# A graph network on one core: tiles of gathered rows kept in a ring in the first two passes, and read by VectorE at slots known at run time

## The diff under test

A tile is fetched once, 665 gathers in place of 704, into a ring of 32 tile slots; GpSimd waits itself for the tiles of the group before and counts them in `landed`. In the sum pass VectorE copies the eight rows of a group from the tile slots to where TensorE read them before; in the MLP pass it adds each row of the group from its tile slot, eight instructions in place of one. The slots, and the tiles needed, come from tables in SBUF which VectorE loads to registers. ScalarE copies no indices in these passes. The preparation computes the tables, and the order of indices by step is stored and brought back for the later passes. The units of the MLP pass that lay beside the rows in `GT` now work in `acc`.

```diff
+        def fetch_tiles(eng, table, over):
+            tables_stored(eng)
+            to = by_tiles(table.shape[1])[1]
+
+            def has_landed(n):
+                eng.wait_ge(*ring_tiles[n % RING](n // RING, min(G, T - n * G) - 1))
+                eng.sem_inc(landed.sem, 1)
+
+            for n in range(NT):
+                k = n % RING
+                if n >= RING:
+                    eng.wait_ge(*over(loaded(eng, "over", tiles_over, n - RING, 1, NG - 1, for_waits=True)[0]))
+                    apart(eng)
+                for t in range(n * G, min(n * G + G, T)):
+                    eng.indirect_dma_start(
+                        out=to[:, t % (RING * G), :], out_offset=None, in_=table,
+                        in_offset=bass.IndirectOffsetOnAxis(ap=srcT[:, t:t + 1], axis=0),
+                    ).then_inc(ring_tiles[k].sem, 16)
+                    if t % G == G // 2 and n:
+                        has_landed(n - 1)
+            if T % G <= G // 2:
+                has_landed(NT - 2)
+            has_landed(NT - 1)
+
+        def landed_steps(eng, p, of):
+            ring = by_tiles(D)[1]
+            last = isinstance(p.g, int) and p.g == NG - 1
+            at = loaded(eng, "slots", slots_of_steps, p.g, G, RING * G - 1)
+            need = loaded(eng, "need", tiles_needed, p.g, 2, NT - 1, for_waits=True)
+            parts = [(0, G // 2, need[0]), (G // 2, G, need[1])]
...
+            for a, z, group in parts:
+                eng.wait_ge(*landed(group))
+                for j in range(a, z):
+                    ins = of(j, ring[:, bass.ds(at[j], 1), :].rearrange("p o w -> p (o w)"))
+            return ins
...
 # sum_pass: GpSimd, ScalarE, VectorE (after add_group), TensorE
-                    fetch_groups(eng, NG, table, sums)
+                    fetch_tiles(eng, table, copied)
-                        if p.has(RING):
-                            copy_index(eng, p.plus(RING))
+                        if p.has(0):
+                            eng.wait_ge(*sums(p.g - RING))
+                            landed_steps(eng, p, lambda j, rows: eng.tensor_copy(by_tiles(D)[0][:, p.k, j, :], rows)).then_inc(copied.sem, 1)
-                            eng.wait_ge(*ring_rows[p.k](p.i))
+                            eng.wait_ge(*copied(p.g))
...
 # mlp_pass: GpSimd, SyncE, ScalarE, VectorE
-                    fetch_groups(eng, NG, table, prodded)
+                    fetch_tiles(eng, table, prodded)
+                    eng.wait_ge(*landed(NT - 1))
+                    eng.dma_start(srcT[:, :], src_steps).then_inc(src_loaded, 16)
-                        if p.has(RING):
-                            copy_index(eng, p.plus(RING))
-                            eng.wait_ge(*ring_rows[a.k](a.i))
                             eng.wait_ge(*toedge(a.g))
                             eng.wait_ge(*values(a.g - 1))
-                            eng.tensor_tensor(prod[:, :, :], psD[:, :, :], GT[:, a.k, :, 0:D], ALU.add).then_inc(prodded.sem, 1)
+                            landed_steps(eng, a, lambda j, rows: eng.tensor_tensor(prod[:, j, :], psD[:, j, :], rows, ALU.add))\
+                                .then_inc(prodded.sem, 1)
```

More of the change, by code:

```diff
@@ L50, in has, with sweep @@
         return not isinstance(self.g, int) or 0 <= self.g + d < self.n
-def sweep(eng, n, turn, early=0, late=0):
+def sweep(eng, n, turn, early=0, late=0, tail=0):
     head = -(-late // RING) if late else 1
-    last = (n - early) // RING
+    last = (n - max(early, tail)) // RING
     for p in range(-early, head * RING):
@@ L76, in program @@
     SP_ = SC * P
+    NT = -(-T // G)
     FULL, REST = N // P, N % P
@@ L83, in program @@
     assert D == P and NB % G == 0 and REST and NG * G == STEPS and NG % RING == 0
+    assert NT % RING == 0 and T % G == 1 and NT + RING <= NG
     first_drams = {h: nc.dram_tensor(f"first_dram{h}", [SP_ * h, P], F32, kind="Internal").ap()
@@ L90, in program @@
     block_dram = nc.dram_tensor("block_dram", [SP_], I32, kind="Internal").ap()
+    src_steps = nc.dram_tensor("src_steps", [P, SP_], I32, kind="Internal").ap()
     tables = [nc.dram_tensor(f"table{i}", [NP, w], F32, kind="Internal").ap()
@@ L121, in program @@
         identb = sb("identb", [P, P], BF16)
-        iota = sb("iota", [P, P])
         stageD = sb("stageD", [P, 2, G, 3 * HEADS1], BF16)
         zerob = sb("zerob", [1, 512], BF16)
-        GT = sb("GT", [P, RING, G, 2 * D])
+        rows_of_edges = sb("rows_of_edges", [P, RING * G * 2 * D + HEADS1 + G * D])
+        flatG = rows_of_edges[:, 0:RING * G * 2 * D]
+        GT = flatG.rearrange("p (r g w) -> p r g w", r=RING, g=G)
+        prod = rows_of_edges[:, RING * G * 2 * D + HEADS1:].rearrange("p (g e) -> p g e", g=G)
+        slots_of_steps = sb("slots_of_steps", [1, SP_], I32)
+        tiles_needed = sb("tiles_needed", [1, NG * 2 + 1], I32)
+        tiles_over = sb("tiles_over", [1, NT - RING], I32)
         consts = sb("consts", [P, 4, 1])
@@ L136, in program @@
         V = sb("V", [P, 2, G, DH])
-        prod = sb("prod", [P, G, D])
         lg = sb("lg", [P, 2, G * HEADS1])
@@ L164, in top, with by_tiles @@
             return ap.bitcast(BF16)[..., 1::2]
+        def by_tiles(w):
+            size = RING * G * w
+            return (rows_of_edges[:, 0:size].rearrange("p (r g w) -> p r g w", r=RING, g=G),
+                    rows_of_edges[:, size:2 * size].rearrange("p (n w) -> p n w", w=w))
         def wide(ap, n):
@@ L181, in program, with loaded @@
         reg_sets = {}
-        def loaded(eng, which, table, g, n, most, of=None):
+        def loaded(eng, which, table, g, n, most, of=None, for_waits=False):
             if (eng.engine, which) not in reg_sets:
@@ L187, in loaded @@
             eng.load(regs, table[0:1, bass.ds(g * (of or n), n)])
+            if for_waits:
+                if (eng.engine, which, "held") not in reg_sets:
+                    reg_sets[eng.engine, which, "held"] = [eng.alloc_register(f"{which}_held_{j}") for j in range(n)]
+                held = reg_sets[eng.engine, which, "held"]
+                for r, to in zip(regs, held):
+                    eng.reg_alu(to, r, 0, ALU.max)
+                regs = held
             return [eng.snap(r, min_val=0, max_val=most) for r in regs]
@@ L199, in program @@
         noted.per = G
-        ring_rows = [Count(sem(f"rows{r}"), 1, 16 * G) for r in range(RING)]
+        ring_tiles = [Count(sem(f"tiles{r}"), G, 16) for r in range(RING)]
+        landed, copied, src_loaded = Count(sem("landed")), Count(sem("copied")), sem("src_loaded")
         ring_hot = [Count(sem(f"hot{r}"), 1, 16) for r in range(RING)]
@@ L234, in program @@
         tb_i = sb("tb_i", [P, 2, SC], I32)
-        iota_i = sb("iota_i", [P, P], I32)
-        hmask = sb("hmask", [P, HEADS1])
+        iota_i, iota = Ot32[:, 0, 0, :].bitcast(I32), Ot32[:, 0, 1, :]
+        hmask = Ot32[:, 0, 3, 0:HEADS1]
         acol = sb("acol", [P, 6])
-        adiag = sb("adiag", [P, 4, HEADS1])
-        ones_row = sb("ones_row", [1, P])
+        adiag = Ot32[:, 0, 4, 0:4 * HEADS1].rearrange("p (k h) -> p k h", k=4)
+        ones_row = Ot32[0:1, 0, 2, :]
         wraw = V[:, :, :, :].rearrange("p a g e -> p (a g e)")[:, 0:10 * D].rearrange("p (k f) -> p k f", f=D)
-        flatG = GT[:, :, :, :].rearrange("p r g w -> p (r g w)")
-        rows = [flatG[:, i * SP_:(i + 1) * SP_].rearrange("p (c e) -> p c e", c=SC) for i in range(6)]
-        assert 6 * SP_ <= RING * G * 2 * D and T <= 1024 and SP_ <= 1024
+        rows = [flatG[:, i * SP_:(i + 1) * SP_].rearrange("p (c e) -> p c e", c=SC) for i in range(8)]
+        assert 8 * SP_ <= RING * G * 2 * D and T <= 1024 and SP_ <= 1024
+        tile_rows = rows[6].bitcast(I32)
+        tile_zeroed = sem("tile_zeroed")
+        WHOLE, MORE, LEFT = E // P // P, E // P % P, E % P
+        assert WHOLE == SC - 1 and 0 < MORE < P and LEFT
         W0, WEA, WEB, WN, W1R, W2R, WQR, WKR, WVR, WSR = range(10)
@@ L256, in _ @@
                 eng.dma_start(src_pad[0:E].rearrange("(a n) -> a n", a=8), src.rearrange("(a n) -> a n", a=8))\
+                   .then_inc(load_sem, 16)
+                eng.wait_ge(tile_zeroed, 1)
+                eng.dma_start(tile_rows[:, 0:WHOLE, :], src[0:WHOLE * P * P].rearrange("(c p e) -> p c e", p=P, e=P))\
+                   .then_inc(load_sem, 16)
+                eng.dma_start(tile_rows[0:MORE, WHOLE, :], src[WHOLE * P * P:E - LEFT].rearrange("(p e) -> p e", e=P))\
+                   .then_inc(load_sem, 16)
+                eng.dma_start(tile_rows[MORE:MORE + 1, WHOLE, 0:LEFT], src[E - LEFT:E].rearrange("(a e) -> a e", a=1))\
                    .then_inc(load_sem, 16)
@@ L272, in _ @@
                 eng.dma_start(acol[:, 4:5], b1.rearrange("(f o) -> f o", o=1)).then_inc(load_sem, 16)
-                eng.wait_ge(load_sem, 16 * 28)
+                eng.wait_ge(load_sem, 16 * 31)
             @block.gpsimd
@@ L279, in _ @@
                     eng.sem_inc(c.sem, c.base)
```

(95 more changed lines are left out.)

2 lines of the change are left out of this document (1 added, 1 removed).

## The program it belongs to

```python
h = relu(layernorm(x))                                    # 5000 x 128
x = x + (segment_sum(h[src], dst) / degree) @ W0.T + b0   # layer 0: mean of neighbours
h = relu(layernorm(x))
e = relu(concat(h[src], h[dst]) @ W_edge.T)               # layer 1: an MLP on each edge
x = x + relu(segment_mean(e, dst) @ W_node.T + b_node)
# layer 2: two graph attention layers of 16 heads; layer 3: dot attention of 2 heads
```

## Baseline

| | us |
|---|---|
| median of 3 runs (6823.77 to 6831.67) | 6826.46 |
| the profiled execution's own time | 6823.64 |
| its span in the trace | 6821.9 |
| busy: PE 49%, DVE 40%, ACT 31%, POOL 50% | 3345.8, 2697.0, 2103.5, 3437.8 |
| first to last matmul on gathered rows in the sum pass | 123.4 to 1209.9 |
| first to last addition of gathered rows in the MLP pass | 1242.0 to 2487.8 |

### One profiled run, no edit

How to read it: one execution, slowest core, us unless ns; L and a number is a source line. 1 busy time by engine, 2 the same in 40 slices (tenths; PEclk the granted TensorE clock), 3 DMA queues, 4 the chain that set the end, 5 groups by cost and what they waited for, 6 DMA issues and landing times.

```text
span 6821.9 us, 113042 instructions
## 1 busy us (share of the span) xinstructions
PE 3345.8 (49%) x30004; PEld 2897.9 (42%) x30005; DVE 2697.0 (40%) x6412; ACT 2103.5 (31%) x6369; POOL 3437.8 (50%) x3641
## 2 busy tenths in 40 slices
PE   1545445444444454454454534444444555555555
PEld 1434334333333343444444534444444455555454
DVE  4222223211111144444444544444445644444445
ACT  1111112222222233444444434444444322222222
POOL 3666664455555525555555355455454444444443
PEclk9565666767776665556555655555666666666666
DMA  4222222222222222222222232222222333333332
GB/s 114 91 87 88 90 85 83 80 74 78 75 76 77 75 56 75 78 78 82 78 78 82 56 83 81 77 78 81 77 77 62 103 97 100 96 98 96 98 95 80
DMA packets 342830, 564.68 MB, mean 83 GB/s; under 512 B 90413, under 2 KB 160957, under 8 KB 342622
## 3 DMA queue, kind: packets, MB, share of 16 engines
q0 software_dynamic: 124288, 289.37, 16.1%
q1 hardware_dynamic: 218354, 273.42, 12.7%
HBM read 490.31 MB, written 72.84 MB: 83 GB/s over the span
## 4 chain that ended last, share of the span: by engine, by line
another core or an unknown queue 48%; DVE 17%; PE 14%; issue 13%; ACT 3%; DVEq 2%; ACTq 1%; POOL 1%; DMA 0%; SPq 0%; POOLq 0%
PE psA L1564 7%; PE psDS L1189 3%; DVE acc L1683 2%; PE psDS L1542 2%; DVE prod L1589 1%; PE psA L1230 1%; DVE lg L1598 1%; DVE seg L1605 1%; DVE lastmax L1615 1%; DVE lastmax L1613 1%; DVE below L1661 1%; DVE V L1670 1%; DVE prod L1396 1%; DVE lastmax L1617 1%
## 5 line engine op out<-in xcount | busy, mean ns | idle before, releaser
L1165 POOL DMA_INDIRECT GT<-table,srcI x3520 | 3355.5, 953 | 3202.6 <-DVE V L1670 1403.7
L1564 PE MATMUL psA<-V,O 128*128 128x144 f32 (+1 forms) x4176 | 988.6, 425 | 10.8 <-ACT psA L1500 5.5
L1189 PE MATMUL psDS<-nodeQ,Ot 128*128 x2816 | 605.7, 390 | 658.3 <-ACT Ot L1181 559.8
L1564 PEld LDWEIGHTS psA<-V,O 128*128 128x128 f32 x4176 | 918.0, 314 | 17.2 <-issue 11.8
L1189 PEld LDWEIGHTS psDS<-nodeQ,Ot 128*128 128x128 f32 x2816 | 544.6, 290 | 696.4 <-issue 691.3
L1519 PE MATMUL psDS<-stageD,Ot 128*128 128x16 bf16 x4224 | 251.4, 173 | 804.2 <-issue 802.9
L1519 PEld LDWEIGHTS psDS<-stageD,Ot 128*128 128x128 bf16 x4224 | 184.3, 102 | 878.2 <-issue 860.4
L1683 DVE TENSOR_TENSOR acc<-acc,psA 128x1296 f32 (+1 forms) x261 | 381.2, 1460 | 413.8 <-remote 349.8
L1661 DVE TENSOR_TENSOR below<-lg,psDS 128x128 f32<-128x128 f32 (+1 forms) x264 | 62.4, 236 | 1157.8 <-remote 1156.6
L1500 ACT COPY psA<-consts 128x1296 f32<-128x1296 f32 (+1 forms) x261 | 315.0, 1207 | 628.4 <-DVE acc L1683 471.9
L1550 PE MATMUL psDS<-newM,Ot 128*128 128x16 bf16 (+1 forms) x6336 | 256.5, 175 | 430.2 <-issue 291.3
(11 more groups left out here) (244 smaller groups left out, 5286.0 us busy)
## 6 DMA issues: line engine op xcount, KB each, us to landing
Ob<-onehots SPq DMA_DIRECT2D x352, 256.0 KB
Ot<-onehots_turned SPq DMA_DIRECT2D x352, 256.0 KB
GT<-table,srcI POOLq DMA_INDIRECT x3520
onehots<-Ob SPq DMA_DIRECT2D x88, 256.0 KB
onehots_turned<-Ot SPq DMA_DIRECT2D x88, 256.0 KB
first<-first_dram SPq DMA_DIRECT2D x176, 64.0 KB
first_dram<-GT SPq DMA_DIRECT2D x18, 384.0 KB, 5.1
table<-nodeQ SPq DMA_DIRECT2D x40, 128.0 KB, 1.9
```

What stands on the lines that cost most here:

```text
L1165: eng.indirect_dma_start(out=GT[:, p.k, j, 0:table.shape[1]], out_offset=None, in_=table, in_offset=bass.IndirectOffsetOnAxis(ap=srcI[:, p ...
L1189: ins = eng.matmul(psD[:, j, :], Ot32[:, p.q, j, :], at_block(nodeQ, b[j], D), start=True, stop=True)
L1564: ins = eng.matmul(to, O[:, p.q, j, :], V[:, p.q, j, 0:VW], start=False, stop=j == G - 1, skip_group_check=True)
```

## Forecast, written ahead of the run

Both changed passes were taken as bound by GpSimd's gather issue plus stalls. Gathers -98, index-copy stalls -100, VectorE +30 and preparation +10 gave -158 us, about 6670 us, range 6480 to 6870 us.

## Measured

The kernel now needs 1.0% more time.

| | before | changed |
|---|---|---|
| median us (4 runs each, one chip) | 6829.07 | 6897.73 |
| ratio, 95% interval | | 1.010 (1.0085 to 1.0115) |
| span of the profiled execution | 6821.9 | 6897.8 |
| start to the first sums | 123.4 | 132.1 |
| sum pass, first to last matmul on rows | 1086.5 | 1178.7 |

The account below looks back on a forecast made before the run.

Parts of the forecast that it names:

- both passes go at the pace of GpSimd's gathers plus its stalls: Sum and MLP passes: GpSimd's gather issue plus stalls sets the pace, 12.4 and 14.2 us a group.
- Fewer gathers on the path one for one: Sum and MLP passes: 39 gathers fewer at 1.26 us save 49 us in each, 98 us in all.
- VectorE's new work: Both passes: row reads at run-time slots add 3.3 us a group (sum), 2.1 us (MLP); about 30 us visible.
- The prediction's own way to the slower side: Both passes: landing waits and VectorE's pieces join one chain, 475 us less 98, about 7200 us; slower given 0.22.
- A third of the stalls on the index copy would go: MLP pass: index copy leaves ScalarE's turn; of up to 308 us of GpSimd stall, 100 us saved.
- Ten us of preparation: Preparation: it becomes longer, costing 10 us.

## Looking back

### Why the prediction was wrong

The forecast was 6670 us, 2.3% faster; measured was 6897.73 for 6829.07 us, 1.0% slower. That both passes go at the pace of GpSimd's gathers plus its stalls was read rightly from the profile. What the change does to the stalls was not.

**The main cause.** In the first pass GpSimd issues sixteen gathers, two groups, and then stalls until a slot of the ring comes free; each pair's length is the sixteen gathers plus this stall. Before, TensorE's sums freed the slot and the stall was 3.9 us. Now VectorE's copies free it, and the median stall is 7.25 us: 304 us in all for 157. In one stall of the changed kernel, 3.0 us pass until TensorE's sums are seen, and then VectorE adds them (1.4 us), loads registers (0.8 us) and copies (1.3 us) before GpSimd may go on, 0.8 us later. The fewer gathers give back 49 us of these 146, and the pass is 92 us longer. That a later release costs this was shown on the kernel before: with GpSimd made to wait for VectorE's addition and no longer for the sums, all else alike, it became 0.77% (53 us) slower. Its first pass took 1137.0 us for 1086.5. With the two register loads moved ahead of the addition, the changed kernel became 31 us shorter, by about 0.7 us of each stall. With the copies moved ahead of the addition it gained nothing; by its timeline the slot that GpSimd lacks comes free with the next group's copies, which stand behind the same addition.

**Fewer gathers on the path one for one, 49 us in each pass: held in the first pass.** With one gather in eight left out of it, the kernel before became 1.8% (125 us) faster, for 88 gathers of 1.26 us, 111 us. For the MLP pass no run tests it: it became 39 us shorter, with 49 us of gathers and 10 us of stalls less, and with 15 us more between its last gather and its last addition.

**VectorE's new work, of which 30 us would show since the engine is mostly idle: the step that failed.** In the sum pass it brought 146 us of stall. The work itself was guessed too large and not too small: 2.3 us of copies a group, where eight took 1.29 us (367 us of VectorE in the pass for 248). Wrong was to weigh it by the engine's idle share. Its place counts: the copies, and the addition before them in VectorE's order, stand between the moment when TensorE's sums are seen and the moment when GpSimd may go on, and there each microsecond is paid. The prediction's own way to the slower side had all of VectorE's pieces paid in one chain with sums and additions, on every group of both passes, 475 us. The chain is there, but it is paid once in a pair, and only the first pass became longer.

**A third of the stalls on the index copy would go, 100 us: missed.** The copy is gone and its wait with it, but the big stalls of the MLP pass went from 325.5 only to 315.8 us. They had another floor: while GpSimd issues on, TensorE's results are seen late. In the sum pass of the changed kernel every second group's sums reach VectorE and ScalarE some 12 us after TensorE's last matmul, 3.0 us after GpSimd's last gather. With GpSimd made to wait in the sum pass for the landing of each eight gathers, the lags of 12 us went and the kernel became 1.3% faster than the changed one. With that wait in both passes it became 3.3% faster, 6672.79 us or 0.9767 of the kernel before, and the MLP pass took 1087 us for 1206. That this is near the forecast of 6670 us is luck: it comes from a pause that the prediction didn't have, and as the kernel before wasn't run with it, how much of the gain the change itself would keep is open.

**Ten us of preparation: held,** 8.7 us to the first sums. From the end of the MLP pass on the kernel took 14 us more (4347.9 for 4334.1). The kernel before, with one wait changed in its first pass, took 4347.7 us there, so this isn't shown to come from the change.

**A rival that the rows rule out.** The Trainium skill, page "SBUF — State Buffer", section "SBUF: two separate sides", states that an fp32 copy within SBUF puts VectorE in a mode of two ports that locks GpSimd out of the port by which it writes descriptors. By that the eight copies would have made the gathers beside them longer. This trace doesn't show it: between 250 and 1240 us, 76 gathers that overlap a copy have a median of 0.952 us and at most 0.968 us, 502 others a median of 0.952 us. Whether these short copies ran in that mode isn't shown.

**What stays open.** What holds TensorE's results back isn't shown. That it hangs on gathers in a row is shown: the pause ended the lags of 12 us, and in the changed kernel all 39 sums that were done by the fifth gather after a stall were seen within 0.15 us, all 35 that were done at the eighth or later were late. It isn't as simple in the kernel before, where 72 of 79 sums were seen over 1.5 us late, some while GpSimd issued on. Whether the matmul itself ends late or only its signal travels late is not shown. The Trainium skill, page "Perfetto Trace Analysis", section "Summary: the profiler window per engine type", states that the end of a TensorE instruction in a profile is an estimate. So the 12 us may lie in either. One stretch of the kernel before speaks for the signal: TensorE's transposes of 531.60 to 532.21 us reach ScalarE at 545.67, though TensorE had started its next sixteen matmuls on gathered rows at 537.40. No run separates the two. The same pause in the kernel before, pauses of other lengths, and the three later passes, where GpSimd still issues sixteen in a row at times, weren't tried.

### What to carry to other kernels

When a ring's slot is freed by another engine, list what that engine must do, in its own order, between the event that it waits for and the release: each of these microseconds is the producer's stall, however idle the engine is on average. Before a wait is counted as saved, look at what would end the next one; here an odd lag, engines that start long after their input is done and just after GpSimd falls silent, was in the trace from the beginning. Moving an instruction ahead in an in-order engine frees a slot early only if the release that is lacking next comes ahead of the wait too.

### What the runs showed of the hardware

- In the changed kernel, with GpSimd's indirect gathers issued one behind another every 1.26 us, sixteen in a row, the other engines saw TensorE's sums late where they were done at the eighth gather or later: by 12.2 us in the median, and 3.0 us after the last gather (5th to 95th percentile 2.6 to 3.1 us over the late sums between 250 and 1240 us). With eight in a row and a pause of 2.9 us, 63 of 78 sums were seen within 1.5 us.
- The gathers themselves weren't held: 0.95 us each, and landed 2.1 to 5.2 us after issue, median 2.5 us.
- Eight copies of 128 x 128 fp32 within SBUF take 223 ns each and 1.29 us together; the loads of eight slots and two tile numbers to VectorE's registers took 0.60 and 0.53 us.
